# A fused group norm, 3x3 convolution and residual add: fine weights by accumulating DMA, weight scaling on ScalarE, and a reordered first unit

**Profiler page.** The page is one execution under the profiler, slowest core; times in us unless marked ns, Lnnn a source line. Parts: engine busy times, 40 slices in busy tenths (PEclk is TensorE's granted clock), DMA queues, the critical chain, the costliest instruction groups (busy, mean ns, idle before and its releaser), DMA issues.

```text
span 2731.2 us, 40879 instructions
## 1 busy us (share of the span) xinstructions
PE 2677.4 (98%) x15396; PEld 1510.9 (55%) x15396; DVE 2556.8 (94%) x2607; ACT 2125.4 (78%) x1868; POOL 220.6 (8%) x266
## 2 busy tenths in 40 slices
PE   3999999999999999999999999999999999999998
PEld 2555555555555555555555555555555555555555
DVE  8999999999999999999999999999999999999997
ACT  5887788787877878787777787878778787887773
POOL 0000000000000000000000000000000000000000
PEclk7999999999999999999999999999999999999999
DMA  3675665665766756656667567566666576575653
GB/s 135 143 176 123 160 169 120 172 158 127 177 143 141 174 117 168 170 118 169 159 128 175 141 143 173 134 150 171 124 162 170 119 172 159 126 177 132 153 115 93
DMA packets 73963, 405.36 MB, mean 148 GB/s; under 512 B 8208, under 2 KB 8208, under 8 KB 40848
## 3 DMA queue, kind: packets, MB, share of 16 engines
q0 software_dynamic: 36720, 133.71, 36.8%
q1 hardware_dynamic: 37152, 270.81, 26.3%
HBM read 136.58 MB, written 134.22 MB: 99 GB/s over the span
## 4 chain that ended last, share of the span: by engine, by line
PE 50%; DVE 28%; issue 11%; ACT 6%; DMA 4%; DVEq 0%; ACTq 0%; SPq 0%
PE prod L411 37%; PE prod L424 13%; DVE diff L597 5%; DMA v_lo<-item 4%; DVE xbuf L648 2%; ACT xn L248 2%; DVE diff L611 2%; DVE sumdiff L629 2%; DVE item L550 2%; DVE sumdiff L630 2%; ACT v_lo L265 2%; DVE xbuf L663 2%; DVE item L554 1%; DVE first L656 1%; DVE item L604 1%
## 5 line engine op out<-in xcount | busy, mean ns | idle before, releaser
L411 PE MATMUL prod<-v_hi,u_hi 128*128 128x504 f16 (+1 forms) x3072 | 1168.2, 380 | 27.6 <-DVE v_lo L582 24.1
L411 PE MATMUL prod<-v_lo,u_hi 128*128 128x504 f16 (+1 forms) x3072 | 1168.0, 380 | 0.0
L411 PE MATMUL prod<-v_hi,u_lo 128*128 128x504 f16 (+1 forms) x3072 | 1168.0, 380 | 0.0
L265 ACT ACTIVATE v_lo<-item 128x2048 f16<-128x2048 f32 x255 | 486.8, 1909 | 309.6 <-DVE item L557 157.7
L424 PE MATMUL prod<-v_hi,ue_hi 128*128 128x256 f16 x2048 | 559.2, 273 | 4.7 <-DVE sumdiff L630 2.5
L424 PE MATMUL prod<-v_hi,ue_lo 128*128 128x256 f16 x2048 | 559.0, 273 | 0.0
L424 PE MATMUL prod<-v_lo,ue_hi 128*128 128x256 f16 x2048 | 559.0, 273 | 0.0
L411 PEld LDWEIGHTS prod<-v_hi,u_hi 128*128 128x128 f16 x3072 | 301.1, 98 | 385.7 <-issue 25.9
L411 PEld LDWEIGHTS prod<-v_hi,u_lo 128*128 128x128 f16 x3072 | 301.2, 98 | 364.2 <-issue 2.2
L411 PEld LDWEIGHTS prod<-v_lo,u_hi 128*128 128x128 f16 x3072 | 301.2, 98 | 356.8 <-issue 1.5
L269 ACT ACTIVATE v_hi<-item 128x2048 f16<-128x2048 f32 x255 | 483.7, 1897 | 0.0
(11 more groups left out here) (101 smaller groups left out, 2322.6 us busy)
## 6 DMA issues: line engine op xcount, KB each, us to landing
xbuf<-in_x_dram SPq DMA_DIRECT2D x128, 1024.0 KB, 6.5
out_dram<-xbuf SPq DMA_DIRECT2D x128, 1024.0 KB, 4.2
v_lo<-item POOLq DMA_DIRECT2D x255, 512.0 KB, 5.8
xbuf<-in_L_conv_weight_dram SPq DMA_DIRECT2D x1, 1152.0 KB, 5.2
item<-in_L_conv_weight_dram SPq DMA_DIRECT2D x1, 1152.0 KB, 7.6
```

What stands on the lines that cost most here:

```text
L265: nc.scalar.activation(v_lo[:, k, :], item[:, k % 2, :], ACT.Copy, scale=-1.0).then_inc(nhi_ready, 1)
L411: ins = nc.tensor.matmul(bank[:, :, o0:o1], w[:, 2 * k + b, col:col + P], v[:, ci, :, b, o0 + kw - 1:o1 + kw - 1], start=(n == 0), stop=(n ...
```

**Old kernel.**

- time, median of 3 runs: 2732.53 us (2732.26 to 2732.55)
- time of the profiled execution: 2733.06 us
- its span: 2731.2 us
- TensorE (PE) busy: 2677.4 us, 98%
- VectorE (DVE) busy: 2556.8 us, 94%
- ScalarE (ACT) busy: 2125.4 us, 78%
- GpSimd (POOL) busy: 220.6 us, 8%
- accumulating DMA of the rows: x255, 861 ns to issue, 5.8 us to landing
- fine weights made on VectorE (L716): 1.75 us for 128x1536

**Computes.**

```python
def gn(v, G=32, eps=1e-5):                 # x is (32, 256, 64, 64) float32
    g = v.reshape(B, G, C // G, H, W)
    m, s = mean(g, (2, 3, 4)), var(g, (2, 3, 4))
    return ((g - m) / sqrt(s + eps)).reshape(v.shape)

out = x + conv3x3(gn(x), weight, pad=1)    # weight is (256, 256, 3, 3) float32
```

**Modification.**

- Raw weights: ScalarE scales the first half, VectorE the second; each half has its own chain of maximum, power and reciprocal. The transposes go half by half over eight PSUM banks instead of six.
- The factors of the points (1/6, 1/24, 1/4) are moved into the scale of the raw weights and into the constants by which products are scaled back, seven instead of four.
- The fine weights of points 3 and 4 and of the end points, made on VectorE, are made as a negated copy on ScalarE and an accumulating DMA issued by GpSimd.
- The pass that sums x wrote a float16 copy into `extra`; it writes back onto x, and waits on other users of `extra` are dropped.
- The subtraction in `rows_end` becomes two.
- ScalarE has an order of its own for unit 0.

```diff
+            for k in range(2):
+                add_weights(k + 1, u_lo[:, 2 + k, :], fours[k], u_added[k])
+            for l in range(2):
+                add_weights(3 + l, ue_lo[:, l, 0:2, :],
+                            wT[2 * l].rearrange("p (b n) -> p b n", b=KW)[:, 0:3:2, :], outer_added[l])
+            add_item(1)
+            add_item(2)
+            for l in range(2):
+                add_weights(5 + l, ue_lo[:, l, 2:4, :], tmix[:, l], inner_added[l])
...
-                wait_all(act, (x_loaded[h][c], 16 * (i + 1)), (squares_ready, CH * i),
-                         (sums_ready, before), (x_done, ends))
-                nc.scalar.activation(extra[:, :, :].rearrange("p j n -> p (j n)").bitcast(f16),
-                                     xbuf[:, par, h, c, :], ACT.Copy,
+                wait_all(act, (x_loaded[h][c], 16 * (i + 1)), (squares_ready, CH * i), (sums_ready, before))
+                nc.scalar.activation(xbuf[:, par, h, c, :], xbuf[:, par, h, c, :], ACT.Copy,
...
+            def unit_first():
+                norm_edges(0, 1)
+                norm_rows(0, 0, 1, 0)
+                act.wait_ge(outer_added[1], 16)
+                act.wait_ge(tmixed, 2)
+                copy_first(0, A, 0)
+                norm_rows(0, 0, 1, 1)
+                act.wait_ge(u_added[0], 16)
+                minus_high(0, E0)
+                act.wait_ge(outer_added[0], 16)
+                act.wait_ge(tmixed, 1)
+                high(0, E0)
+                for l in range(2):
+                    act.wait_ge(tmixed, l + 1)
+                    high_weights(ue_hi[:, l, 2:4, :], tmix[:, l], 1.0)
+                    minus_weights(ue_lo[:, l, 2:4, :], tmix[:, l])
+                copy_first(0, A, 1)
+                minus_high(0, E5)
+                high(0, E5)
+                add_up(1, 1, 0, 0)
+                copy_first(0, B, 0)
+                minus_high(1, A)
+                copy_first(0, B, 1)
+                keep_inner(0, 0)
+                high(1, A)
+                keep_inner(0, 1)
+                add_up(1, 1, 0, 1)
+                add_up(1, 1, 1, 0)
+                add_up(1, 1, 1, 1)
+                minus_high(1, B)
+                high(1, B)
+                square_up(1, 1, 0)
+                square_up(1, 1, 1)
...
+            def minus_weights(dst, src):
+                nc.scalar.activation(dst, src, ACT.Copy, scale=-1.0).then_inc(u_minus, 1)
...
+            act.wait_ge(wrec_ready, 1)
+            nc.scalar.activation(wraw[0], wraw[0], ACT.Copy, scale=wrec[:, 0:1]).then_inc(w_scaled_act, 1)
...
-                nc.vector.tensor_tensor(planar, left, right, ALU.subtract)
+                nc.vector.tensor_tensor(planar[:, 0], left[:, 0], right[:, 0], ALU.subtract)
+                nc.vector.tensor_tensor(planar[:, 1], right[:, 1], left[:, 1], ALU.subtract)
...
+            centre(0)
             dve.wait_ge(wt_ready, 9)
             w0, w1, w2 = wT
-            nc.vector.tensor_tensor(mix[0], w0, w2, ALU.add).then_inc(mixed, 1)
-            centre(0)
+            nc.vector.scalar_tensor_tensor(mix[0], w2, 0.25, w0, ALU.mult, ALU.add).then_inc(mixed, 1)
...
             variance(0)
-            low_weights(0, u_lo[:, 0, :], mix[1], -1.0 / 6, u_hi[:, 0, :])
+            nc.vector.scalar_tensor_tensor(fours[1], w1, -2.0, even, ALU.mult, ALU.add).then_inc(mixed, 1)
             make_gain(0)
-            low_weights(1, u_lo[:, 1, :], mix[0], -1.0 / 6, u_hi[:, 1, :])
+            low_weights(0, u_lo[:, 0, :], mix[1], u_hi[:, 0, :])
+            low_weights(1, u_lo[:, 1, :], mix[0], u_hi[:, 1, :])
             rows_first()
-            low_weights(2, u_lo[:, 2, :], mix[3], 1.0 / 24, u_hi[:, 2, :])
-            low_weights(3, u_lo[:, 3, :], mix[2], 1.0 / 24, u_hi[:, 3, :])
             rows_b(0)
...
-            for l, (w, f) in enumerate(((w0, 0.25), (w2, 1.0))):
-                low_weights(4 + 2 * l, ue_lo[:, l, 0, :], w[:, 0:TAP], f, ue_hi[:, l, 0, :])
-                low_weights(5 + 2 * l, ue_lo[:, l, 1, :], w[:, 2 * TAP:3 * TAP], -f, ue_hi[:, l, 1, :])
-            for l, f in enumerate((0.25, 1.0)):
-                low_weights(8 + l, ue_lo[:, l, 2:4, :], tmix[:, l], 0.5 * f, ue_hi[:, l, 2:4, :])
```

More of the change, by code:

```diff
@@ L28, in groupnorm_conv3x3_residual @@
     TAP_SCALE = 2.0 ** 14
+    TAP_PART = 24.0
     LAST = IMAGES - 1
@@ L34, in groupnorm_conv3x3_residual @@
     END_BANKS = ((2, 3), (4, 5))
-    N_U = 10
     x_v = x.rearrange("n (c p) (h r) w -> n h c p (r w)", p=P, h=2)
@@ L79, in groupnorm_conv3x3_residual @@
         wrec = sb("wrec", [P, CH], f32)
-        unsc = sb("unsc", [P, 4, CH], f32)
+        unsc = sb("unsc", [P, 7, CH], f32)
+        UNSC = (-4.0, 4.0, 1.0, 2.0, -2.0, 6.0, -6.0)
+        FROM_A, MINUS_A, FROM_B, TWICE_B, MINUS_TWICE_B, FROM_E, MINUS_E = range(7)
         wT = [v_hi[:, E0:E5 + 1, :].rearrange("p k n -> p (k n)").bitcast(f32)[:, 0:UCOL],
@@ L89, in groupnorm_conv3x3_residual @@
         wraw = [wbuf[:, 0:C * 9], item[:, :, :].rearrange("p b n -> p (b n)")[:, 0:C * 9]]
-        mix = [wbuf[:, 0:UCOL], wbuf[:, UCOL:2 * UCOL]] + [
-            u[:, :, :, :].rearrange("p l k n -> p (l k n)").bitcast(f32)[:, 0:UCOL] for u in (ue_hi, ue_lo)]
+        mix = [wbuf[:, 0:UCOL], wbuf[:, UCOL:2 * UCOL]]
+        even = ue_hi[:, :, :, :].rearrange("p l k n -> p (l k n)").bitcast(f32)[:, 0:UCOL]
+        fours = [v_lo[:, E0:E5 + 1, :].rearrange("p k n -> p (k n)").bitcast(f32)[:, 0:UCOL], wT[1]]
         tmix = wbuf[:, 0:4 * TAP].rearrange("p (l k n) -> p l k n", l=2, k=2)
-        prod = ctx.enter_context(nc.psum_tensor("prod", [P, 6, NPIX], f32))
+        middle = wbuf[:, 2 * UCOL:2 * UCOL + 2 * TAP].rearrange("p (l n) -> p l n", l=2)
+        prod = ctx.enter_context(nc.psum_tensor("prod", [P, 8, NPIX], f32))
         w_loaded = [sem(f"w_loaded{c}") for c in range(CH)]
@@ L101, in groupnorm_conv3x3_residual @@
         wscale_step = sem("wscale_step")
+        wrec_ready = sem("wrec_ready")
+        w_scaled_act = sem("w_scaled_act")
         w_scaled = sem("w_scaled")
@@ L109, in groupnorm_conv3x3_residual @@
         u_ready = sem("u_ready")
+        middle_ready = sem("middle_ready")
+        u_minus = sem("u_minus")
+        u_added = [sem(f"u_added{k}") for k in range(2)]
+        outer_added = [sem(f"outer_added{l}") for l in range(2)]
+        inner_added = [sem(f"inner_added{l}") for l in range(2)]
         table_ready = sem("table_ready")
@@ L185, in _ @@
                 if h == 1:
-                    sp.wait_ge(u_ready, N_U)
+                    for l in range(2):
+                        sp.wait_ge(inner_added[l], 16)
                 for c in range(CH):
@@ L210, in _, with add_weights, add_item @@
                                base=0, pattern=[[-1, P]], channel_multiplier=1).then_inc(const_ready, 1)
-            for n in range(1, 8 * IMAGES):
+            def add_weights(n, dst, src, done):
+                pool.wait_ge(u_minus, n)
+                pool.dma_start(dst, src, accum_op=ALU.add).then_inc(done, 16)
+            def add_item(n):
+                pool.wait_ge(nhi_ready, n)
+                pool.dma_start(v_lo[:, item_kind(n), :], item[:, n % 2, :],
+                               accum_op=ALU.add).then_inc(lo_added[item_kind(n)], 16)
+            for k in range(2):
[7 more added lines that the diff above has]
+                add_weights(5 + l, ue_lo[:, l, 2:4, :], tmix[:, l], inner_added[l])
+            for n in range(3, 8 * IMAGES):
                 pool.wait_ge(nhi_ready, n)
@@ L219, in _, with add_up @@
         def _(act):
-            def add_up(i, par, h, c, ends=0):
+            def add_up(i, par, h, c):
                 before = 2 * c + h if isinstance(i, int) and i == 0 else 4 * i + 2 * h + c
-                wait_all(act, (x_loaded[h][c], 16 * (i + 1)), (squares_ready, CH * i),
-                         (sums_ready, before), (x_done, ends))
-                nc.scalar.activation(extra[:, :, :].rearrange("p j n -> p (j n)").bitcast(f16),
-                                     xbuf[:, par, h, c, :], ACT.Copy,
+                wait_all(act, (x_loaded[h][c], 16 * (i + 1)), (squares_ready, CH * i), (sums_ready, before))
+                nc.scalar.activation(xbuf[:, par, h, c, :], xbuf[:, par, h, c, :], ACT.Copy,
                                      accum_out=sums[:, CH * h + c:CH * h + c + 1]).then_inc(sums_ready, 1)
@@ L275, in copy_first, with keep_inner @@
                 wait_all(act, (first_done, 4 * u + 2 * k + c + 1), slot)
-                ins = nc.scalar.activation(first[:, c, 0, :], bank, ACT.Copy, scale=unsc[:, 0, c:c + 1])
+                ins = nc.scalar.activation(first[:, c, 0, :], bank, ACT.Copy,
+                                           scale=unsc[:, FROM_A if k == A else FROM_B, c:c + 1])
                 if k == B:
-                    ins = nc.scalar.activation(first[:, c, 1, :], bank, ACT.Copy, scale=unsc[:, 1, c:c + 1])
+                    ins = nc.scalar.activation(first[:, c, 1, :], bank, ACT.Copy,
```

(142 more changed lines are left out.)

**Forecast.** TensorE was taken as the bound, never waiting from the second unit on. Unit 1 would start near 8 us earlier, with perhaps half a microsecond given back: 2732.5 - 7.5 = 2725.0 us, range 2721.5 to 2729.0.

**Outcome.** Run time went up by 2.1%.

| | before | after |
|---|---|---|
| time, median | 2732.54 us (6 runs) | 2789.16 us (2788.85 to 2791.0, 6 runs) |
| ratio, with 95% interval | | 1.0209 (1.0198 to 1.022) |
| time of the profiled execution | 2733.06 us | 2788.97 us |
| its span | 2731.2 us | 2787.2 us |

The kernel became 56.6 us slower. Faster by 7.5 us was forecast.

A forecast was written before the change was run, and what follows sets the result against it.

The forecast's parts named there:

- Loop: From unit 1 on: TensorE never waits, 41.6 us a unit; the change only moves when unit 1 begins.
- The split subtraction: VectorE's subtraction made two: adds near 0.1 us a unit, leaving VectorE still below 41.6 us.
- The write onto x: Summing pass writing back onto x: costs ScalarE nothing that the prediction could see.
- Before the first product: Start, ahead of 45.76 us: mean 3 us earlier than 25.29 us, first product about 2.3 us earlier.
- Unit 0: First unit, 56.2 us long: with fewer VectorE weight passes, outer products end near 94 us instead of 101.97.
- What is given back in unit 1: Start of unit 1: VectorE moves forward only about 6 us with little slack, which may give back half a microsecond.
- The way to the other side: GpSimd's queue: six weight additions of 5.8 us in turn delay B rows, unit 1 some 7 us late, 2739 us; slower 0.05.

**Why the prediction was wrong.**

**The main cause.** The change moved VectorE's loop by six instructions in its code, so that the loop's first five instructions lie just ahead of a border between two pieces of code that VectorE fetches. After each of the 14 backward jumps VectorE stands still, for 3.3 us in front of the pass's first operation as it did before, and then for 3.9 us more in front of the second, where the kernel before stood for 0.5 us at most. That is 54.6 us over the loop; VectorE, busy 94% of the span in the kernel before, could not make it good. TensorE waited 53.9 us in front of end products, straight for VectorE or for ScalarE's copies; 2.4 us of that are still there when the stops are gone. Six unused memsets put ahead of the loop of the otherwise untouched kernel bring the same second stop (4.0 us a pass) and 2788.72 us; eight of them ahead of the loop of the changed kernel take both stops away, and with them 70 of the 80 packets of code that the page counts, and give 2727.43 us. Of what the change computes nothing accounts for the 56.6 us.

**Loop: "the change cannot shorten this stretch, so all it can move is when unit 1 begins".** This is the step that failed. Every unit of the loop was taken to stay at 41.6 us, since TensorE never waited there. But that TensorE did not wait says nothing on how far VectorE was from making it wait. A pass is four units, 166.4 us; in the changed kernel it is 170.5 to 171.5 us from one head to the next. The time follows the second stop nearly one for one, over 14 passes: with six memsets in the kernel before 4.0 us of second stop and 4.0 us lost a pass, with the split subtraction alone in it 2.6 and 3.1, with the whole change 3.9 and 4.3 (60.6 us from unit 2 to the end). The two that have the split lose 0.4 to 0.5 us a pass more than their stop, near the eight times 0.06 us that its work costs in a pass; no run separates the two.

The sign was in the trace of the kernel before: 24 idle stretches of "issue" in front of the line with which a pass begins (L611), 50.9 us in all, 14 of them 3.3 to 4.1 us long and one pass apart. They cost next to nothing only because VectorE had about that much slack: with the stops taken out of the kernel before, by fourteen memsets ahead of its loop, VectorE waited for TensorE twice a pass instead, 2.7 us each time. The prediction did not look into them.

**The split subtraction, "near 0.1 us a unit".** Measured as work, right: the pieces start 0.60 us apart against 1.14 us for the whole, 0.06 us each, twice a unit. As code it was the costly part: alone in the kernel before it added four instructions ahead of the loop and eight to a pass, and the kernel took 2774.87 us.

**The write onto x, costing ScalarE "nothing".** Right: a summing pass over x took 1.90 us before and 1.90 us after.

**Before the first product, 2.3 us.** Right: 45.76 to 43.25 us, 2.5 us, with the mean 3.2 us earlier where 3 were forecast.

**Unit 0, products ending near 94 us.** Right: unit 1 starts at 94.44 us, 7.4 us earlier by the same reading (101.81 before). The forecast had the negated B rows near 55 us, the copy of pair A near 71.6 and the first kept inner product near 86; they came at 54.38, 71.89 and 86.78.

**What is given back in unit 1, "half a microsecond".** Mis-sized: 2.8 us, as unit 1 took 44.4 us instead of 41.6. VectorE's little slack was named, but for most of it the late one was ScalarE: three sums in a row behind the inner copies put its squares late, and behind them the next pair copy, at 108 us. With one of the sums moved into an idle 4.1 us ahead of them unit 1 took 42.7 us (one run). A part belongs to any earlier start: the kernel before, with fourteen memsets, began its unit 1 at 99.66 us and took 42.2 us for it. That term alone takes the gain from 7.5 to under 5 us, which is what the changed kernel shows with its code moved out of the way: 4.7 us under the kernel before. Part of that is the granted clock at the start; against the kernel before with fourteen memsets, its stops gone too, 2.7 us are left (2730.11 to 2727.43, not run side by side).

**The way to the other side, additions in GpSimd's queue.** It did not come. The B rows were issued at 56.57 us behind four weight additions, and TensorE's wait for them was 4.8 us, against 3.5 us before.

**How far the mechanism is shown.** Shown is that the place of the loop in VectorE's code makes the stops, on both kernels, with the second stop standing behind the instruction that the count gives: 11, 5 or 7 instructions into the pass. Shown is also that code is fetched there: every run with the stops has 80 packets of code, five in each of 14 passes, and every run without them has 10. Each is of 8 KB, and those at the borders start near 128 instructions apart. In pieces of 128 a pass that starts 11, 7 or 5 instructions ahead of a border reaches into four of them and fetches its head again each time; started three behind a border, it reaches into three and fetches nothing. That four pieces are held, one of them fetched ahead, would fit these counts, but is inferred from them. The Trainium skill, Runtime: NRT & Kernel Launch, section "Instruction fetch mechanics", has the same kind of stall with blocks of 256 instructions of which two are held; the traces here differ in the size of a piece. That the stop at the head would go as well had not been expected. Not tried was whether the fetches are lengthened by the loads and stores of x, which kept the DMA engines 98% busy during the second stop (998.3 to 1001.9 us).

**What to carry to other kernels.**

In a loop, idle time put down to "issue" in front of the same instruction at each pass can be a cost of where the code lies. The label alone does not prove it: with the stops gone, VectorE's waits for TensorE of 2.7 us an image had the same label. What tells them apart is the page's row of DMA packets of the kind "instruction" (80 with the stops, 10 without) and whether the queue has a semaphore wait there. Count the engine's instructions ahead of the loop and in it before a change adds or takes any, and when a kernel gets slower in a part that was not touched, try a few empty instructions ahead of the loop before looking for a cause in the work. A busy share does not give the slack: that of VectorE (94%) went with 2.7 us an image, and the stops at the head had already used much of it. When two kernels are compared, give both a good place first; otherwise the place is measured and not the change.

**What was not expected of the hardware.**

- Six one-column memsets, 0.03 us each, outside a loop made a 2732 us kernel 56.6 us slower; fourteen did not.
- After a backward jump of VectorE's loop the first operation came 3.3 us late, and where a second stop followed, the operation behind it started 4.9 to 5.7 us after that first one; a loop entered straight on had neither stop.
- VectorE's code came in packets of 8 KB, 128 of its instructions apart; a loop of 284 or 292 instructions that reached into four such pieces was fetched again in every pass (80 packets in all), and one that reached into three was not (10).
- Waits of under 2 us in a loop in which TensorE is otherwise never idle were followed now and then by a stretch at the lower clock (granted 0.53 at 2225.0 to 2228.6 us, behind waits of 1.6 and 1.9 us); over the span TensorE was busy 7.2 us longer for the same work.
